# Edge sums of two groups turned in one block, the first bias as a matmul row, and one of four scale operations of the norm on ScalarE

## The chip, the cores and the metric

The kernel runs on one core of a Trainium2 chip. The metric is the device time of one launch in microseconds (us); the median of several runs is what counts. TensorE (PE) does the matmuls, VectorE (DVE) and ScalarE (ACT) the elementwise work, GpSimd (POOL) the scatter, and SyncE (SP) issues the DMAs. TensorE's granted clock is given as a share of 2.4 GHz, so 0.50 is 1.2 GHz.

## The reference

There are 100000 nodes of 128 features and 50000 edges of 48 features, sorted by their target node. Edge features are summed per target node, joined to the node's features, sent through a three-layer network, added to the node twice, and normalized per row.

```python
agg_edge = jax.ops.segment_sum(edge_attr, r_idx, num_segments=N_NODES)
h = jax.nn.silu(jnp.concatenate([x, agg_edge], axis=1) @ W1 + b1)   # 176 -> 256
h = jax.nn.silu(h @ W2 + b2)                                        # 256 -> 256
u = x + (x + h @ W3 + b3)                                           # 256 -> 128
return (u - mean(u)) / sqrt(var(u) + 1e-5)
```

## The kernel before

The first 122 us sum the edges of each target within tiles of 125 edges on TensorE, while SP zeroes a table of node sums in HBM. GpSimd scatters the sums into that table by indirect DMAs with an add, until late in the run. Then a software pipeline runs over 200 groups of 500 nodes, written out by hand in steps: in step s each engine does its pieces of several groups in a fixed order, and semaphores join the engines. The first and last steps are unrolled, the rest is a loop of eight steps.

Every float32 factor is split into two float32r parts, `hi` (rounded) and `lo` (the rest), and a product is three matmuls: hi by hi, lo by hi, hi by lo. In step s TensorE does

- layer 1 of group s (10 matmuls of 500 columns: three with the node features and two with the edge sums for each half of 128 hidden units, lines L644 to L648),
- the turn of group s+1's edge sums (L657): four small matmuls with an identity, 126 columns each, which put the sums of 125 nodes, hi and lo beside each other (96 columns of weights), on partitions,
- layer 3 of group s-2 (6 matmuls, L600 to L602), layer 2 of group s-1 (12, L616 to L618), and the turn of the result y of group s-3 back to rows (four `transpose` calls, L629).

Edge sums come in by one DMA per group into `agg_in` [125, 4, 48], 768 contiguous bytes per partition, four slots. VectorE makes their hi part (L1005) and lo part (L1035) two steps ahead. ScalarE copies the turned block, 96 partitions by 500, from PSUM to `aggT` (L766). Layer 1 multiplies it by weights that hold W1's edge rows twice, so that hi and lo are summed in the contraction.

ScalarE in step s: x_hi of s+1 (L752); Silu of layer 1 per half with the bias `b1_col` (L760, twice); `aggT` of s+1 (L766); h1_hi (L777); Silu of layer 2 per half and its hi part (L730, L735); the copy of y to rows (L742). VectorE in step s: statistics of group s-4 (L993, four); agg_hi (L1005); the scaled rows of group s-9, `(y - mean) * rstd`, four operations of 125x128 (L1021); agg_lo (L1035); x_lo (L1042); h1_lo (L1049); y plus x (L963); h2_lo per half (L973, twice). In one step of four the norm's chain of 18 small operations on four groups begins, and in the next it ends, in pieces between these. SP in step s loads x of s+3 and the sums of s+4, and stores the output of group s-9 once VectorE has scaled it.

## Time and profile before

| | us |
|---|---|
| median of 3 runs | 1577.98 (1577.78 to 1578.86) |
| the profiled execution's own time | 1578.38 |
| its span, first to last instruction | 1576.3 |
| PE busy in the span | 1556.1 (99%) |
| DVE busy | 1373.1 (87%) |
| ACT busy | 1268.7 (80%) |
| mean granted TensorE clock | 0.995 |

The span is 2.1 us shorter than the execution's own time, which is the one that compares with the median. A matmul's row gives its start and a duration that overlaps the next one's, so on TensorE the distance between two starts tells what an instruction costs, and not its duration.

### The profile page before, as it was taken

The page shows a single profiled execution, that of the slowest core. Times are in us where ns is not written, and L with a number is a line of the kernel's source. Part 1 is how long each engine was busy: PE and PEld are TensorE (multiplying, and loading weights), DVE is VectorE, ACT ScalarE, POOL GpSimd, SP SyncE. Part 2 cuts the span into 40 slices and gives each one's busy share as a digit, 9 for nine tenths or more (in the row PEclk, how much of TensorE's full clock was granted, in tenths as well). Part 3 has the DMA queues.
Part 4 walks back from the last instruction along what each step waited for, and adds up shares of the span by engine and source line. Part 5 has one row for each costly group of instructions (what it writes and reads, how often), then busy time and mean ns, then how long its engine had stood idle before and what let it go on. Part 6 is the DMA issues. An engine that isn't in the chain of part 4 may idle for free.

```text
span 1576.3 us, 35405 instructions
## 1 busy us (share of the span) xinstructions
PE 1556.1 (99%) x8172; PEld 1325.2 (84%) x8172; DVE 1373.1 (87%) x4032; ACT 1268.7 (80%) x2173; POOL 987.2 (63%) x558
## 2 busy tenths in 40 slices
PE   9999999999999999999999999999999999999996
PEld 8998888888888888888888888888888888888884
DVE  6666899899999998998998989899989898888886
ACT  3337888888888888888888888888888888888886
POOL 6247888887888888888888888887888700000001
PEclk9999999999999999999999999999999999999997
DMA  9954344444454444454445444545444423232322
GB/s 302 335 167 90 51 98 89 99 90 99 89 97 92 96 91 97 89 100 89 96 93 97 92 96 89 99 90 97 93 95 91 98 80 90 79 89 82 89 70 76
DMA packets 264354, 163.17 MB, mean 104 GB/s; under 512 B 173553, under 2 KB 231542, under 8 KB 264322
## 3 DMA queue, kind: packets, MB, share of 16 engines
q1 hardware_dynamic: 97922, 152.28, 33.6%
q0 software_dynamic: 166400, 10.51, 13.1%
q8 instruction: 15, 0.25, 0.1%
q14 instruction: 17, 0.14, 0.0%
HBM read 81.66 MB, written 80.19 MB: 103 GB/s over the span
## 4 chain that ended last, share of the span: by engine, by line
PE 98%; ACT 1%; DVE 1%; DMA 0%; issue 0%; ACTq 0%; SPq 0%; DVEq 0%
PE bank L618 11%; PE bank L616 11%; PE bank L617 11%; PE bank L600 6%; PE bank L644 6%; PE bank L647 6%; PE bank L646 6%; PE bank L648 6%; PE bank L602 6%; PE bank L601 6%; PE bank L645 6%; PE bank L629 6%; PE bank L544 5%; PE bank L657 4%; PE bank L520 2%; ACT y_rows L791 0%
## 5 line engine op out<-in xcount | busy, mean ns | idle before, releaser
L484 POOL DMA_INDIRECT node_sums<-sums_out,rows_out x400 | 898.3, 2246 | 211.6 <-issue 208.8
L730 ACT ACTIVATE h<-bank,b_col 128x500 f32<-128x500 f32 x400 | 271.4, 678 | 197.1 <-PE bank L618 196.8
L973 DVE TENSOR_TENSOR h_lo<-h,h_hi 128x500 fp32r<-128x500 f32 x400 | 271.8, 680 | 139.9 <-ACT h_hi L735 139.0
L618 PE MATMUL bank<-h_hi,w_lo 128*128 128x500 f32 x800 | 311.4, 389 | 0.0
L616 PE MATMUL bank<-h_hi,w_hi 128*128 128x500 f32 x800 | 311.2, 389 | 0.0
L617 PE MATMUL bank<-h_lo,w_hi 128*128 128x500 f32 x800 | 309.9, 387 | 0.0
L735 ACT ACTIVATE h_hi<-h 128x500 fp32r<-128x500 f32 x400 | 249.1, 623 | 17.9 <-ACT h L730 4.2
L760 ACT ACTIVATE h<-bank,b_col 128x500 f32<-128x500 f32 x400 | 248.0, 673 | 2.6 <-PE bank L648 1.9
L1049 DVE TENSOR_TENSOR h_lo<-h,h_hi 128x1000 fp32r<-128x1000 f32 x200 | 240.7, 1203 | 8.6 <-ACT h_hi L777 8.2
L1021 DVE TENSOR_SCALAR out_rows<-y_rows,mean,rstd 125x128 f32<-125x128 f32 x764 | 245.5, 377 | 0.0
L777 ACT ACTIVATE h_hi<-h 128x1000 fp32r<-128x1000 f32 x200 | 208.2, 1041 | 0.0
L502 POOL TENSOR_SCALAR y_rows<-y_rows,mean,rstd 125x128 f32<-125x128 f32 x8 | 6.6, 853 | 300.9 <-DVE rstd L945 300.9
L993 DVE BATCH_NORM_STATS2 stats<-y_rows 125x6 f32<-125x128 f32 x784 | 181.9, 281 | 0.0
L618 PEld LDWEIGHTS bank<-h_hi,w_lo 128*128 128x128 f32 x800 | 150.2, 188 | 31.3
L617 PEld LDWEIGHTS bank<-h_lo,w_hi 128*128 128x128 f32 x800 | 150.2, 188 | 31.1
L616 PEld LDWEIGHTS bank<-h_hi,w_hi 128*128 128x128 f32 x800 | 150.1, 188 | 30.7
L644 PE MATMUL bank<-x_hi,w1x_hi 128*128 128x500 f32 x400 | 173.0, 433 | 1.7 <-issue 1.0
L600 PE MATMUL bank<-h_hi,w_hi 128*128 128x500 f32 x400 | 165.9, 415 | 2.2 <-DVE yT L963 2.2
L647 PE MATMUL bank<-aggT,w1e_hi 96*128 96x500 f32 x400 | 157.4, 393 | 0.0
L646 PE MATMUL bank<-x_hi,w1x_lo 128*128 128x500 f32 x400 | 156.3, 391 | 0.0
L602 PE MATMUL bank<-h_hi,w_lo 128*128 128x500 f32 x400 | 155.9, 390 | 0.0
L648 PE MATMUL bank<-aggT,w1e_lo 96*128 96x500 f32 x400 | 155.5, 389 | 0.0
(111 smaller groups left out, 2867.8 us busy)
## 6 DMA issues: line engine op xcount, KB each, us to landing
x_in<-xT SPq DMA_DIRECT2D x200, 250.0 KB, 4.7
out<-out_rows SPq DMA_DIRECT2D x192, 250.0 KB
node_sums<-out_rows SPq DMA_DIRECT2D x30, 625.0 KB, 8.4
agg_in<-node_sums SPq DMA_DIRECT2D x200, 93.8 KB
edges<-edge_rows SPq DMA_DIRECT2D x50, 196.0 KB, 6.0
node_sums<-sums_out,rows_out POOLq DMA_INDIRECT x400, 4.8
out<-y_rows SPq DMA_DIRECT2D x8, 240.0 KB
yT<-target_rows SPq DMA_DIRECT2D x2, 195.3 KB
```

The source lines that it names most:

```text
L484: nc.gpsimd.indirect_dma_start(table, bass.IndirectOffsetOnAxis(ap=rows_out[:, b, u:u + 1], axis=0), sums_out[:, b, u, :], None, bounds_ch ...
L600: nc.tensor.matmul(o, w3_hi[:, t, :], h2_hi[:, d, t, :], start=(t == 0), stop=False)
L602: last = nc.tensor.matmul(o, w3_lo[:, t, :], h2_hi[:, d, t, :], start=False, stop=(t == HALVES - 1))
L616: nc.tensor.matmul(o, w2_hi[:, t, cols], h1_hi[:, d, t, :], start=(t == 0), stop=False)
L617: nc.tensor.matmul(o, w2_hi[:, t, cols], h1_lo[:, d, t, :], start=False, stop=False)
L618: last = nc.tensor.matmul(o, w2_lo[:, t, cols], h1_hi[:, d, t, :], start=False, stop=(t == HALVES - 1))
L644: nc.tensor.matmul(o, w1x_hi[:, cols], x_hi[:, d, :], start=True, stop=False)
L646: nc.tensor.matmul(o, w1x_lo[:, cols], x_hi[:, d, :], start=False, stop=False)
L647: nc.tensor.matmul(o, w1e_hi[:, cols], aggT[:, d, :], start=False, stop=False)
L648: nc.tensor.matmul(o, w1e_lo[:, cols], aggT[:, d, :], start=False, stop=True)\
L730: nc.scalar.activation(h2[:, m, :], l2_ps[m][:, 0:GROUP], ACT.Silu, bias=b2_col[:, m:m + 1]).then_inc(h2_ready, 1)
L973: nc.vector.tensor_tensor(h2_lo[:, d, m, :], h2[:, m, :], h2_hi[:, d, m, :].bitcast(F32), ALU.subtract).then_inc(h2_lo_ready, 1)
```

## The change

- **Turn.** The edge sums of two groups land side by side in `agg_in` [125, 2, 4, 128]: the even group in columns 0 to 47, the odd one in 64 to 111, the rest zero. Each group still has its own DMA, now with a step of 512 bytes between pieces of 192 bytes in a partition. In every second step (odd s) TensorE turns groups s+1 and s+2 together by four float32 `transpose` calls of 128 columns of weights and 125 columns. The two operations that split the sums ahead of the turn (L1005, L1035 of before) and the float32r identity are gone.
- **Split behind the turn.** ScalarE copies a group's 48 partitions from PSUM to `aggT` as hi; VectorE then subtracts this from PSUM and writes the lo part to the other 48 partitions (a new operation of 48x500). `aggT` has 112 rows instead of 96: 0 to 47, 64 to 111, and between them rows of ones.
- **Bias.** `b1` is a row of the weights of layer 1 opposite a row of ones. The Silu of both halves is one operation over two PSUM banks, 128x1000, without a bias. It waits for both halves of layer 1; before, each half was waited for by itself.
- **Scale.** The fourth of the four scale operations of a group goes to ScalarE as `rstd * y + shift`, after h1_hi; VectorE makes `shift = -mean * rstd` once for four groups. The store waits for both engines.
- GpSimd clears the edge weights, `agg_in` and `aggT` at the start (three memsets more).

```diff
@@ PE
                 if s.has(0):
                     pe.wait_ge(x_lo_ready, s.done(0))
                     pe.wait_ge(aggT_ready, s.done(0))
...
+                    if s.has(-1):
+                        pe.wait_ge(h1_ready, s.done(-1))
                     for m in range(HALVES):
-                        if s.has(-1):
-                            pe.wait_ge(h1_ready, s.done(-1, per=2, plus=m + 1))
...
-                if s.has(1):
-                    pe.wait_ge(agg_split, s.done(1))
+                if s.has(1) and s.slot(1, 2) == 0:
+                    for k in (1, 2):
+                        pe.wait_ge(agg_landed[s.slot(k, AGG_RING)], s.landed(k, AGG_RING))
                     if s.has(0):
                         pe.wait_ge(aggT_ready, s.done(0))
                     for j in range(NODES_J):
-                        last = nc.tensor.matmul(
-                            aggT_ps[0:2 * EDGE_DIM, j * TURNED:(j + 1) * TURNED],
-                            agg_hl[:, d, j, :, :].rearrange("p h c -> p (h c)"),
-                            ident_r[:], start=True, stop=True)
+                        last = nc.tensor.transpose(
+                            aggT_ps[0:2 * TURN_ROWS, j * NODES_P:(j + 1) * NODES_P],
+                            agg_in[:, s.slot(1, AGG_RING) // 2, j, :], ident[0:NODES_P, 0:NODES_P])
@@ ACT
-                    for m in range(HALVES):
-                        act.wait_ge(l1_done, s.done(0, per=2, plus=m + 1))
-                        nc.scalar.activation(h1[:, m, :], l1_ps[m][:, 0:GROUP], ACT.Silu,
-                                             bias=b1_col[:, m:m + 1]).then_inc(h1_ready, 1)
+                    act.wait_ge(l1_done, s.done(0, per=2))
+                    nc.scalar.activation(h1[:], l1_both[:, :, 0:GROUP], ACT.Silu).then_inc(h1_ready, 1)
                 if s.has(1):
-                    act.wait_ge(aggT_done, s.done(1))
...
+                    act.wait_ge(aggT_done, s.pairs(1))
...
+                    rows = HIGH if d else LOW
+                    nc.scalar.activation(aggT[rows, d, :], aggT_ps[rows, 0:GROUP], ACT.Copy).then_inc(agg_hi_ready, 1)
...
+                if s.has(-LAG):
+                    act.wait_ge(shift_ready, s.ring_no * (RING // NORM_BATCH) + ((s.off - LAG) // NORM_BATCH + 1))
+                    if s.has(-LAG - OUT_RING):
+                        act.wait_ge(out_stored[s.slot(-LAG, OUT_RING)], s.landed(-LAG - OUT_RING, OUT_RING))
+                    q, first = s.slot(-LAG) // NORM_BATCH, s.slot(-LAG, NORM_BATCH) * NODES_J
+                    for j in range(SCALED_BY_DVE, NODES_J):
+                        ins = nc.scalar.activation(out_rows[0:NODES_P, s.slot(-LAG, OUT_RING), j, :],
+                                                   y_rows[:, s.slot(-LAG), j, :], ACT.Identity,
+                                                   bias=shift[:, q, first + j:first + j + 1],
+                                                   scale=rstd[:, q, first + j:first + j + 1])
+                    ins.then_inc(act_scaled, 1)
@@ DVE
-                    nc.vector.tensor_copy(agg_hl[:, d, :, 0, :], agg_in[:, s.slot(2, AGG_RING), :, :])\
-                        .then_inc(agg_hi_ready, 1)
...
-                    nc.vector.tensor_tensor(agg_hl[:, d, :, 1, :], agg_in[:, s.slot(2, AGG_RING), :, :],
-                                            agg_hl[:, d, :, 0, :].bitcast(F32), ALU.subtract).then_inc(agg_split, 1)
...
+                if s.has(1):
+                    hi, lo = (HIGH, LOW) if d else (LOW, HIGH)
+                    dve.wait_ge(agg_hi_ready, s.done(1))
+                    nc.vector.tensor_tensor(aggT[lo, d, :], aggT_ps[hi, 0:GROUP], aggT[hi, d, :].bitcast(F32),
+                                            ALU.subtract).then_inc(aggT_ready, 1)
@@ SP
-                        sp.wait_ge(agg_split, s.done(4 - AGG_RING))
+                        sp.wait_ge(aggT_done, s.pairs(4 - AGG_RING))
...
+                    sp.wait_ge(act_scaled, s.done(-LAG))
```

TensorE's order behind layer 1 in a step before (L657 is the turn of edge sums, L600 to L602 layer 3):

```order
L648 MATMUL bank<-aggT,w1e_lo 128x500
L657 MATMUL bank<-ident_r,agg_hl 96x126 x4
L600 MATMUL bank<-h_hi,w_hi 128x500
L601 MATMUL bank<-h_lo,w_hi 128x500
L602 MATMUL bank<-h_hi,w_lo 128x500
```

And now in an even step and, behind the line of dots, in the odd one that follows (L664 is the last matmul of a half of layer 1, L614 to L616 layer 3, L673 the turn):

```order
L664 MATMUL bank<-aggT,w1e_lo 128x500
L614 MATMUL bank<-h_hi,w_hi 128x500
L615 MATMUL bank<-h_lo,w_hi 128x500
...
L664 MATMUL bank<-aggT,w1e_lo 128x500
L673 MATMUL bank<-ident,agg_in 128x125 x4
L614 MATMUL bank<-h_hi,w_hi 128x500
L615 MATMUL bank<-h_lo,w_hi 128x500
```

The turn has left every second step, and has 128 columns of weights in place of 96. ScalarE's order in a step before, from the copy of y on:

```order
L742 ACTIVATE y_rows<-bank 125x512
L752 ACTIVATE x_hi<-x_in 128x500
L760 ACTIVATE h<-bank,b_col 128x500 x2
L766 ACTIVATE aggT<-bank 96x500
L777 ACTIVATE h_hi<-h 128x1000
L730 ACTIVATE h<-bank,b_col 128x500
```

And now:

```order
L757 ACTIVATE y_rows<-bank 125x512
L767 ACTIVATE x_hi<-x_in 128x500
L774 ACTIVATE h<-l_both 128x1000
L782 ACTIVATE aggT<-bank 48x500
L789 ACTIVATE h_hi<-h 128x1000
L799 ACTIVATE out_rows<-y_rows,shift,rstd 125x128
L745 ACTIVATE h<-bank,b_col 128x500
```

Two Silus became one, and a scale operation stands between h1_hi and the Silu of layer 2 (L745). VectorE's order in a step without the norm's chain, before:

```order
L993 BN_STATS stats<-y_rows 125x6 x4
L1005 CAST agg_hl<-agg_in 125x4x48
L1021 TENSOR_SCALAR out_rows<-y_rows,mean,rstd 125x128 x4
L1035 TENSOR_TENSOR agg_hl<-agg_in,agg_hl 125x4x48
L1042 TENSOR_TENSOR x_lo<-x_in,x_hi 128x500
L1049 TENSOR_TENSOR h_lo<-h,h_hi 128x1000
L963 SCALAR_TENSOR_TENSOR yT<-bank,b_half,x_in 128x500
L973 TENSOR_TENSOR h_lo<-h,h_hi 128x500 x2
```

And now:

```order
L1025 BN_STATS stats<-y_rows 125x6 x4
L1045 TENSOR_SCALAR out_rows<-y_rows,mean,rstd 125x128 x3
L1060 TENSOR_TENSOR x_lo<-x_in,x_hi 128x500
L1071 TENSOR_TENSOR aggT<-bank,aggT 48x500
L1077 TENSOR_TENSOR h_lo<-h,h_hi 128x1000
L992 SCALAR_TENSOR_TENSOR yT<-bank,b_half,x_in 128x500
L1002 TENSOR_TENSOR h_lo<-h,h_hi 128x500 x2
```

The split of the sums has moved from two steps ahead of layer 1 to the step just ahead of it, between x_lo and h1_lo, and layer 1 of the next group waits for it.

## Rows read from the trace of the kernel before

**Rows 1.** The page: busy time of each engine, share, instructions.

```profile
...
PE 1556.1 (99%) x8172; PEld 1325.2 (84%) x8172; DVE 1373.1 (87%) x4032; ACT 1268.7 (80%) x2173; POOL 987.2 (63%) x558
...
```

**Rows 2.** Timeline of PE, steady step: start us, us, engine, line, operation, shapes, count.

```profile
...
799.73 0.47 PE L644 MATMUL bank<-x_hi,w1x_hi 128*128 128x500 f32 x1
...
806.32 0.39 PE L618 MATMUL bank<-h_hi,w_lo 128*128 128x500 f32 x1
806.54 0.60 PE L629 MATMUL bank<-ident,yT 128*125 128x128 f32 x4
806.90 0.48 PE L644 MATMUL bank<-x_hi,w1x_hi 128*128 128x500 f32 x1
807.22 0.39 PE L645 MATMUL bank<-x_lo,w1x_hi 128*128 128x500 f32 x1
...
```

**Rows 3.** Timeline of PE, last step of the pipeline, which has no turn of edge sums.

```profile
...
1545.07 0.47 PE L644 MATMUL bank<-x_hi,w1x_hi 128*128 128x500 f32 x1
...
1547.20 0.39 PE L648 MATMUL bank<-aggT,w1e_lo 96*128 96x500 f32 x1
...
1547.65 0.39 PE L601 MATMUL bank<-h_lo,w_hi 128*128 128x500 f32 x1
...
1551.87 0.47 PE L616 MATMUL bank<-h_hi,w_hi 128*128 128x500 f32 x1
...
```

**Rows 4.** Groups of PE by line: count, busy us, mean ns, idle us before.

```profile
...
L629 PE MATMUL bank<-ident,yT 128*125 128x128 f32 x800 | 120.9, 274 | 0.8 <-ACT y_rows L742 0.8
L657 PE MATMUL bank<-ident_r,agg_hl 125*96 125x126 f32 x800 | 95.4, 242 | 0.0
...
L513 PE MATMUL bank<-ident 128*128 128x128 f32 x24 | 5.0, 400 | 2.4 <-POOL ident L391 2.4
...
```

**Rows 5.** Timeline of PE, first steps; in brackets idle before and releaser.

```profile
...
123.24 0.53 PE L657 MATMUL bank<-ident_r,agg_hl 125*96 125x126 f32 x4
124.53 0.47 PE L644 MATMUL bank<-x_hi,w1x_hi 128*128 128x500 f32 x1 [0.76 <-ACT aggT L766]
...
128.34 0.47 PE L644 MATMUL bank<-x_hi,w1x_hi 128*128 128x500 f32 x1 [0.97 <-issue]
...
```

**Rows 6.** Timeline of ACT, the steady step of Rows 2.

```profile
...
801.80 1.24 ACT L760 ACTIVATE h<-bank,b_col 128x500 f32<-128x500 f32 x2
802.92 0.58 ACT L766 ACTIVATE aggT<-bank 96x500 fp32r<-96x500 f32 x1
803.40 1.04 ACT L777 ACTIVATE h_hi<-h 128x1000 fp32r<-128x1000 f32 x1
805.44 0.68 ACT L730 ACTIVATE h<-bank,b_col 128x500 f32<-128x500 f32 x1 [1.00 <-PE bank L618]
...
```

**Rows 7.** Timeline of ACT, the scale operations of the last groups.

```profile
...
1564.20 3.17 ACT L791 ACTIVATE y_rows<-y_rows,shift,rstd 125x128 f32<-125x128 f32 x8
...
```

**Rows 8.** Timeline of DVE, the steady step of Rows 2.

```profile
...
804.64 0.66 DVE L1042 TENSOR_TENSOR x_lo<-x_in,x_hi 128x500 fp32r<-128x500 f32 x1
...
805.31 1.18 DVE L1049 TENSOR_TENSOR h_lo<-h,h_hi 128x1000 fp32r<-128x1000 f32 x1
...
806.50 0.72 DVE L963 SCALAR_TENSOR_TENSOR yT<-bank,b_half,x_in 128x500 f32<-128x500 f32 x1
...
```

**Rows 9.** Waits: who waited for whom, us in total, times, longest us.

```profile
...
DVE h_lo L973 <- ACT h_hi L735: 139.0, 284, 0.6
...
PE bank L600 <- DVE yT L963: 2.2, 1, 2.2
...
```

**Rows 10.** Timeline of SP, the load of group 2's edge sums.

```profile
...
121.62 0.31 SPq L354 DMA_DIRECT2D agg_in<-node_sums  x1
...
```

**Rows 11.** Timeline of DVE, the first use of group 2's edge sums.

```profile
...
124.94 0.30 DVE L1005 CAST agg_hl<-agg_in 125x192 fp32r<-125x192 f32 x1 [0.70 <-DMA agg_in<-node_sums]
...
```

**Rows 12.** The page's DMA issues: count, median us to landing.

```profile
...
node_sums<-sums_out,rows_out POOLq DMA_INDIRECT x400, 4.8
...
```

**Rows 13.** Stretch near the end: us, busy by engine; then clock, DMA.

```profile
...
1560.00:1562.00 2.00, 1.70 (x7) 1.23 (x5) 1.11 (x4) 0.26 (x1) 2.00 (x4) 0.50 0.12 45
...
```

More of the change, by code:

```diff
@@ L215, in build_gnn @@
         zeros = out_rows[:].rearrange("p g j c -> p (g j c)")
[L218 removed]
+        l1_both = ctx.enter_context(nc.psum_tensor("l1_both", [128, HALVES, 512], F32))
+        bank = [l1_both[:, 0, :], l1_both[:, 1, :]]
+        bank += [ctx.enter_context(nc.psum_tensor(f"bank{i}", [128, 512], F32)) for i in range(2, 8)]
         l1_ps, l2_ps = bank[0:2], bank[2:4]
@@ L638, in step @@
                     pe.wait_ge(aggT_ready, s.done(0))
+                    if not s.in_loop and s.group(0) == 0:
+                        pe.wait_ge(ones_made, 1)
+                    if s.has(-1):
+                        pe.wait_ge(h1_ready, s.done(-1))
                     for m in range(HALVES):
                         cols = slice(m * 128, (m + 1) * 128)
-                        if s.has(-1):
-                            pe.wait_ge(h1_ready, s.done(-1, per=2, plus=m + 1))
                         o = l1_ps[m][:, 0:GROUP]
@@ L786, in _ @@
                 copy_y(s)
+            before = last // NORM_BATCH
             for ready, g in ((1, 0), (1, 2), (2, 4), (2, 5), (3, 6)):
-                act.wait_ge(shift_ready, ready)
+                act.wait_ge(shift_ready, before + ready)
                 for j in range(NODES_J):
@@ L946, in chain_op, with shift_rows @@
                 ins.then_inc(done, 1)
+            def shift_rows(q, cols, done, count):
+                dve.wait_ge(done, count)
+                nc.vector.scalar_tensor_tensor(shift[:, q, cols], mean[:, q, cols], -1.0, rstd[:, q, cols],
+                                               ALU.mult, ALU.mult).then_inc(shift_ready, 1)
             def norm_op(s, lag, k):
@@ L980, in step @@
                 second_half = s.off % NORM_BATCH == 0 and s.has(-5)
+                if second_half and s.has(-5 - RING):
+                    dve.wait_ge(act_scaled, s.done(-5 - RING))
                 def norm_part(k1, k2):
@@ L1018, in step @@
                                     * NORM_OPS)
-                    for j in range(NODES_J):
+                    for j in range(SCALED_BY_DVE):
                         k = s.slot(-LAG, NORM_BATCH) * NODES_J + j
@@ L1111, in _ @@
             row_stats(last + 5)
+            dve.wait_ge(act_scaled, held)
             row_stats(last + 6, then=[(a_op, j) for j in range(NODES_J)])
```

83 lines of the change are left out of this document (39 added, 44 removed).

## The prediction

> **What bounds the kernel now.** I read the page's busy times first: TensorE is busy for 1556.1 of 1576.3 us, VectorE and ScalarE are well below it [rows 1]. A busy TensorE can still wait in small pieces, so the waits come next. TensorE's longest wait in the whole run is one of 2.2 us near the end, while VectorE waits 139.0 us and ScalarE 1.00 us in the step shown, both for work that TensorE or ScalarE has not yet finished [rows 6, 9]. So in the steady pipeline a step lasts as long as TensorE's instructions take one behind the other, and the change is worth what it does to that sum, as long as nothing else comes to need more than a step. The timeline of TensorE gives the sum: from one layer 1 to the next is 806.90 - 799.73 = 7.17 us [rows 2]. The last step of the pipeline has no group whose edge sums are still to be turned; from its layer 1 (1545.07) to the next matmul behind the turn of y (1551.87) is 6.80 us, with all other matmuls in it [rows 3].
>
> **What the change does to TensorE.** The old turn of edge sums costs 7.17 - 6.80 = 0.37 us a step. Its four matmuls are one record each, and there are 800 in the run, so 200 turns [rows 4]. The new turn does not occur in the trace, but the turn of y is the same call with nearly the same size: four float32 transposes, 125 columns of weights where the new ones have 128, and 128 columns moved where the new ones have 125. It stands between a matmul that starts at 806.32 and one at 807.22, 0.90 us apart [rows 2]; the same two distances without a turn between are 1547.20 to 1547.65, 0.45 us [rows 3]. So it costs 0.45 us. As bounds of the new turn I take 0.37 us, the old turn with its 96 columns of weights, and 1.67 us, four times a plain float32 matmul of 128x128: 12 such calls at the start of the kernel left 24 records in 5.0 us, 0.42 us a call [rows 4]. I take 0.45: it is the same call, and leaves one record per call, as 800 for 200 turns of y show.
>
> Two steps now last 6.80 + 6.80 + 0.45 = 14.05 us in place of 14.34, 7.02 us each. The weights of layer 1 get 112 rows in place of 96, which I count at nothing: a matmul on 96 rows (L648) and one on 128 (L601) both take 0.39 us [rows 3].
>
> **What the change does to ScalarE.** In the step shown it idles 1.00 us before the Silu of layer 2 [rows 6], so its work is 6.17 us a step. Two Silus of 500 columns take 802.92 - 801.80 = 1.12 us, the copy of 1000 columns 1.04 us [rows 6]; one Silu of 1000 columns lies between, I take 1.08. Eight scale operations take 3.17 us [rows 7], so one 0.40. Sum: 6.17 - 0.04 + 0.40 = 6.53, against 7.02.
>
> What matters more is the time at which things fall, since the Silu now waits for both halves. I count from the start of layer 1. Its last matmul starts at 1547.20 - 1545.07 = 2.13 and takes 0.39, so the Silu runs from 2.55 to 3.63, the next copy (distance 0.48, duration 0.58) writes the hi part of the sums by 4.21, h1_hi ends at 5.15 and the scale at 5.55. The Silu of layer 2 began at 805.44 - 799.73 = 5.71 in a step with the old turn, so TensorE lets it go at 5.34 in a step without a turn and at 5.79 in one with the new one. In even steps ScalarE comes 0.21 us late to it, in odd ones 0.24 us early. From there to the next Silu of layer 1 it needs 801.80 + 7.17 - 805.44 = 3.53 us, so in the even step it is there at 9.08, and layer 1 is done at 6.80 + 2.55 = 9.35. The lag is made up in each step.
>
> **What it does to VectorE.** Layer 1 of the next group now waits for the lo part. The nearest row to the new operation is the add that also reads PSUM, 0.72 us for 128x500 [rows 8]; less would be 0.66, the subtraction from SBUF. Before, x_lo began at 804.64 - 799.73 = 4.91 and h1_lo at 5.58 [rows 8]. Even if VectorE were no earlier than that, the lo part would be ready at 5.58 + 0.72 = 6.30, and TensorE asks for it at 6.80 at the earliest. In fact two splits of 192 columns and one scale of 128 columns ahead of it are gone, which I count at nothing. Behind it wait h1_lo, the add and the split of h2. h1_lo would end at 5.58 + 0.72 + 1.18 = 7.5, and layer 2 of the next step begins behind 16 matmuls of some 0.23, at 10.5; the last has the 139.0 us of waiting [rows 9], 0.7 us a step, to give.
>
> **What it does to the loads.** A load of edge sums is issued behind the store, which now waits until ScalarE's scale at 5.55; the odd group is needed three steps later at 2.4. That leaves 21.1 - 5.55 + 2.4 = 17.9 us. Group 2's load was issued at 121.62 and held VectorE until 124.94, so it took 3.3 us [rows 10, 11]. It had 125 pieces of 768 bytes and now has 500 of 192. Bounds: 3.3 us, and four times that, 13.3. Both fit, so I count nothing; without that cover each microsecond too much costs a third of one per step. The Trainium skill, page DMA: Bandwidth & Descriptors, section Specifications, sets 512 bytes as the smallest transfer for full rate and says that below it the engine reads, modifies and writes. No row here shows what this does to a plain load; by the rows the sum stays, by the rule it is the fourth rival below.
>
> **What the start costs.** The first layer 1 waits for the copy of the first turn (0.76 us of idle) [rows 5]; now VectorE's 0.72 stands behind that copy, so it starts at 125.25 in place of 124.53. For the second the chain is: 125.25 + 2.52 for layer 1, 1.08 Silu, 0.58 copy, 0.72 subtraction, some 0.05 of handing over, 130.2. Before, it began at 128.34 [rows 5]. So 1.9 us are lost, once. From the third group on layer 2 or more stands between two layers 1 and hides this chain. The three memsets on GpSimd lie ahead of a scatter that waits for the table, and I count them at nothing.
>
> **Sum.** Behind the second layer 1 come 198 turns of 0.37 = 73.3 us before, and 99 of 0.45 = 44.6 us now. That is 28.7 us less, 26.8 with the start. The profiled execution took 1578.38 us, 0.4 above the median of 1577.98: 1578.38 - 26.8 = 1551.6, or 1551 beside the median.
>
> **Rivals.**
> 1. *TensorE's clock falls at the start.* Between its first and second layer 1 TensorE would idle for some 2.4 us. The only wait of that size, 2.2 us before layer 3 near the end [rows 9], was followed by a granted clock of 0.50, the level of 1.2 GHz [rows 13]. Against it: at the end there was little work on both sides of the gap. At most the half clock lasts as long as from 1560 to the end of the span, 16 us, and costs 8: 1559.
> 2. *A new turn costs no more than an old one*, since it has as many matmuls: 99 times 0.37 saved, less 1.9, is 34.7 us, 1543. Against it: the turn of y.
> 3. *ScalarE becomes the bound.* It decides from 7.02 us of work a step on, 0.49 above my sum; if the scale and the merged Silu together take 0.6 us more than I say, a step lasts 7.13 and the time is 1551 + 198 x 0.11 = 1573. Against it: both have rows near them.
> 4. *The loads come late*, the rival on the other side. The scatter moves 125 pieces of 192 bytes in 4.8 us from issue to landing [rows 12]. Were a load of 500 such pieces to take four times that, 19.2 us, it would miss the 17.9, and three steps less 3.15 would have to hold it: 7.45 a step, 0.43 more than 7.02, 85 us, 1636. It slows the kernel from a landing of 18.4 us on, where a step is back at 7.17. Against it: the scatter adds in HBM, and four times the pieces need not take four times as long. The Trainium skill's rule on transfers below 512 bytes (same page and section) speaks for it.
> 5. *The new transposes run as plain float32 matmuls*: 99 x (1.67 - 0.74) = 92 us more, and 1.9: 1672. It would decide from 0.72 us a turn on. Only the warm-up rows speak for it.
>
> **How the numbers follow.** Chances: the forecast 0.76, rival 1 0.10, rival 2 0.03, rival 3 0.05, rivals 4 and 5 0.03 each. The range reaches from rival 2 to rival 1, 1543 to 1560, and leaves out 3, 4 and 5. A measurement of this kernel tells some 0.2%, 3.2 us, from no change. Faster: the forecast, rivals 1 and 2 and most of 3, 0.92. Slower: rivals 4 and 5, 0.06. The same: the rest of rival 3, 0.02.
>
> **What would show it.** On TensorE: steps of 6.80 and 7.25 us in turn, no idle before layer 1 from the third group on, a turn in every second step. On ScalarE: one Silu of 1.1 us, a scale of 0.4 us, and idle time before the Silu of layer 2 in odd steps only. On VectorE: an operation of 48x500 of 0.7 us that ends well before layer 1. At the start: the second layer 1 at 130.2 us, the clock at 1.00 behind it. Idle time before layer 1 or the turn in the steady steps, released by the subtraction or by a load, would make the prediction wrong, and so would odd steps of more than 7.5 us.

## The result: 1.6 per cent faster, 1552.79 us

The changed kernel takes 1552.79 us (median of 4 runs, 1551.59 to 1554.44) beside 1578.42 (1577.78 to 1578.94) for the kernel before on the same chip: ratio 0.984, 95% interval 0.982 to 0.986. The forecast was 1551 us with a range of 1543 to 1560. The profiled execution took 1554.44 us with a span of 1552.6; it is the longest of the four.

The first row of the profile after, busy time by engine, answers to [rows 1]:

```profile
...
PE 1528.1 (98%) x7772; PEld 1298.9 (84%) x7772; DVE 1400.5 (90%) x3688; ACT 1336.1 (86%) x2164; POOL 947.8 (61%) x561
...
```

TensorE has 28 us less to do and VectorE and ScalarE have more, 27 and 67 us; TensorE is still the busiest. The timeline of TensorE in two steps that follow each other, as in [rows 2, 3] (start, us, engine, line, operation, shapes, count; layer 1 begins at each L660 shown, L673 is the new turn):

```profile
...
813.10 0.47 PE L660 MATMUL l_both<-x_hi,w1x_hi 128*128 128x500 f32 x1
...
819.88 0.47 PE L660 MATMUL l_both<-x_hi,w1x_hi 128*128 128x500 f32 x1
...
822.23 0.59 PE L673 MATMUL bank<-ident,agg_in 125*128 125x125 f32 x4
822.58 0.47 PE L614 MATMUL bank<-h_hi,w_hi 128*128 128x500 f32 x1
...
827.10 0.47 PE L660 MATMUL l_both<-x_hi,w1x_hi 128*128 128x500 f32 x1
...
```

The step without a turn takes 819.88 - 813.10 = 6.78 us, the one with a turn 7.22: 14.00 for the pair, where it was 14.34. The new turn costs 0.44 us; by the same count the old one cost 7.17 - 6.78 = 0.39.

From the third group on, the whole run can be split with three rows. The first is the start of the third group's layer 1 before; the next two are the start of the third and of the last group's layer 1 after. The last group's layer 1 of before is in [rows 3].

```profile
...
133.78 0.39 PE L644 MATMUL bank<-x_hi,w1x_hi 128*128 128x500 f32 x1
...
```

```profile
...
139.77 0.39 PE L660 MATMUL l_both<-x_hi,w1x_hi 128*128 128x500 f32 x1
...
1521.16 0.47 PE L660 MATMUL l_both<-x_hi,w1x_hi 128*128 128x500 f32 x1
...
```

Between them lie 1545.07 - 133.78 = 1411.29 us before and 1381.39 after: 29.9 less in 197 steps. The start is 6.0 us longer, and what follows the last layer 1 takes 31.2 and 31.4. So 29.9 - 6.0 - 0.2 = 23.7, the difference of the two spans.

**The start.** TensorE's first wait for the one-hot spread (L535), the first turn, and the first two layers 1 after; in brackets the idle time before and what ended it:

```profile
...
9.24 0.72 PE L535 MATMUL l_both<-h_lo,h_hi 128*125 128x500 f32 x2 [1.84 <-DVE h_lo L831]
...
125.74 0.59 PE L673 MATMUL bank<-ident,agg_in 125*128 125x125 f32 x4
127.75 0.46 PE L660 MATMUL l_both<-x_hi,w1x_hi 128*128 128x500 f32 x1 [1.42 <-issue]
...
132.71 0.72 PE L660 MATMUL l_both<-x_hi,w1x_hi 128*128 128x500 f32 x1 [2.46 <-DVE aggT L1071]
...
```

The first turn was at 123.24 [rows 5] and is now at 125.74: 2.5 us are lost before any node is worked on. From there to layer 1 it takes 2.01 us in place of 1.29, and from the first layer 1 to the second 4.96 in place of 3.81. From the second to the third it takes 7.06 in place of 133.78 - 128.34 = 5.44. In sum 2.5 + 0.7 + 1.15 + 1.6 = 6.0. The last of these is the clock: in the run with an extra turn, told below, the clock stays at 1.00 here and the same distance is 5.50. Two stretches of 4 us behind the second layer 1, after (us, busy time and number of PE, PEld, DVE, ACT, POOL; then granted clock, DMA share, GB/s):

```profile
...
130.00:134.00 4.00, 1.54 (x5) 1.13 (x4) 1.69 (x2) 3.14 (x4) 0.82 (x2) 0.84 0.71 164
134.00:138.00 4.00, 4.00 (x17) 3.24 (x16) 0.78 (x2) 1.13 (x2) 3.69 (x2) 0.73 0.14 9
...
```

TensorE had idled for 2.46 us. Its matmuls of 500 columns then took 0.62 us in place of 0.39 for 3.4 us (to 136.1), the level of 1.2 GHz, and came back to 2.4.

The first 2.5 us begin on VectorE, which has to make two casts before TensorE can spread the targets. Its timeline at the start, after, two casts of 50x1000; the two casts of the kernel before (L802, L805) took 0.69 and 0.70 us:

```profile
...
4.64 1.93 DVE L827 CAST h_lo<-yT 50x1000 fp32r<-50x1000 int32 x1 [4.64 <-DMA yT<-target_rows]
6.61 1.37 DVE L830 CAST h_lo<-yT 50x1000 fp32r<-50x1000 int32 x1
...
```

GpSimd at the same time: a clear that both kernels have (L415) and two of the new ones:

```profile
...
4.05 1.09 POOL L415 MEMSET x_in<- 1x1200 f32 x1
5.09 0.94 POOL L416 MEMSET agg_in<- 125x1024 f32 x1
5.99 1.45 POOL L417 MEMSET aggT<- 112x1000 f32 x1
...
```

The first cast starts while the older clear still runs and ends at 6.57, 0.6 us after the third clear has begun; the second cast is stretched as well. The first spread, which needs both, begins at 9.24 in place of 7.62. The Trainium skill, page SBUF — State Buffer, section Who interferes with whom, says that VectorE and GpSimd share a pair of ports, that a cast can hold it, and that whichever of the two issues second is blocked until the first is done. The trace agrees: in this execution and in six of the experiments below with the clears in this place the cast starts between 4.64 and 5.16 and ends at 6.56 or 6.57 each time, 0.69 after some 5.9, about where the first of the new clears ends; a cast merely slowed down would end later when it starts later.

The later spread is 1.6 of the 2.5 us. The rest goes with the clock once more, which fell behind TensorE's wait of 1.84 us for the spread (same columns as above):

```profile
...
10.00:13.00 3.00, 3.00 (x11) 2.10 (x11) 2.85 (x5) 0.72 (x3) 0.00 (x0) 0.50 1.02 337
...
```

In the second execution of the changed kernel, told below, the clock is 1.00 in this stretch, and the first turn comes at 124.74, 1.5 us later than before instead of 2.5.

**ScalarE and VectorE in the steady steps.** ScalarE in a step with a turn, after (L774 the merged Silu, L782 the copy, L799 the scale, L745 the Silu of layer 2), to hold against [rows 6]:

```profile
...
808.43 1.01 ACT L774 ACTIVATE h<-l_both 128x1000 f32<-128x1000 f32 x1 [0.34 <-PE l_both L664]
809.33 0.57 ACT L782 ACTIVATE aggT<-bank 48x500 fp32r<-48x500 f32 x1
809.80 1.03 ACT L789 ACTIVATE h_hi<-h 128x1000 fp32r<-128x1000 f32 x1
810.73 0.48 ACT L799 ACTIVATE out_rows<-y_rows,shift,rstd 125x128 f32<-125x128 f32 x1
811.58 0.68 ACT L745 ACTIVATE h<-bank,b_col 128x500 f32<-128x500 f32 x1 [0.37 <-PE bank L632]
...
```

The waits after (who waited for whom, us in total, times, longest), against [rows 9]:

```profile
...
ACT h L774 <- PE l_both L664: 54.6, 139, 3.4
ACT h L745 <- PE bank L632: 36.3, 99, 0.8
DVE h_lo L1002 <- ACT h_hi L750: 35.2, 81, 0.7
...
PE l_both L660 <- DVE aggT L1071: 2.5, 1, 2.5
...
```

ScalarE waits before the Silu of layer 2 in 99 steps, those with a turn. VectorE's wait for the hi part of h2 has shrunk from 139.0 to 35.2 us: it has much less to give than before. The list names TensorE's wait for the new lo part once, at the start. It hides some more, since a matmul's recorded end overlaps the next. Of the 99 even steps, 12 take 6.87 to 7.22 us in place of 6.78, 3.1 us too much in sum; I call these late. One of them on TensorE (turn of y L643, layer 1 L660):

```profile
...
433.83 0.47 PE L660 MATMUL l_both<-x_hi,w1x_hi 128*128 128x500 f32 x1
...
440.25 0.60 PE L643 MATMUL bank<-ident,yT 128*125 128x128 f32 x4
440.88 0.46 PE L660 MATMUL l_both<-x_hi,w1x_hi 128*128 128x500 f32 x1
...
```

Layer 1 follows the turn of y after 0.63 us, where it is 0.35 elsewhere. VectorE in the same step, up to the lo part (L1071), with operations of the norm ahead of it:

```profile
...
434.76 0.50 DVE L959 TENSOR_SCALAR st<-st 125x16 int32<-125x16 int32 x1
...
437.35 0.34 DVE L1045 TENSOR_SCALAR out_rows<-y_rows,mean,rstd 125x128 f32<-125x128 f32 x1
437.61 0.47 DVE L966 SCALAR_TENSOR_TENSOR st<-st 125x16 f32<-125x16 f32 x1
...
438.35 0.53 DVE L1045 TENSOR_SCALAR out_rows<-y_rows,mean,rstd 125x128 f32<-125x128 f32 x1
...
438.99 0.18 DVE L966 SCALAR_TENSOR_TENSOR st<-st 125x16 f32<-125x16 f32 x1
...
440.09 0.68 DVE L1071 TENSOR_TENSOR aggT<-bank,aggT 48x500 fp32r<-48x500 f32 x1
...
```

GpSimd's copies of the scatter at that time:

```profile
...
437.51 1.27 POOL L482 COPY sums_out<-edges 125x384 f32 x1
438.00 0.91 POOL L485 COPY rows_out<-scatter_rows 125x8 int32 x1
...
```

L1071 ends at 440.77 and layer 1 starts at 440.88: TensorE waits for it. It had no idle time ahead of it; VectorE was busy all through the step. Beside the copies L966 takes 0.47 us in place of 0.18, and one L1045 0.53 in place of 0.34. Beside the scatter's own instruction (L499) small operations are stretched too: L959 at 434.76 takes 0.50 us, and 0.16 in the steps in which GpSimd does nothing beside it. This is the step in four that also carries the end of the norm's chain and the shift. In a step of the other kind L1071 ended at 817.98, 1.9 us before its layer 1 (819.88).

What the copies add can be read within this one execution. In 48 steps of this kind, from the ninth step on, L1071 ends 6.90 us after the step's layer 1 (median of the 16 in which a copy starts 2.9 to 10.5 us before the next layer 1) or 6.19 us after it (the other 32). An even step of 6.78 us needs it by some 6.68, since layer 1 starts 0.1 us behind it at the earliest. All 12 late steps are among the 16, and none comes after the scatter's end.

**The loads.** The row of SyncE's queue on the page, packets, MB and share of 16 engines, before and after:

```profile
...
q1 hardware_dynamic: 97922, 152.28, 33.6%
...
```

```profile
...
q1 hardware_dynamic: 172780, 152.28, 36.2%
...
```

74,858 packets more took 0.362 x 1552.6 - 0.336 x 1576.3 = 32 us more of all engines, 0.16 us a load, and no engine waited for such a load. The cover is smaller than the 17.9 us of the prediction, though. This load of an odd group, and the turn that needs it, lie 14.06 us apart:

```profile
...
822.17 0.86 SPq L365 DMA_DIRECT2D agg_in<-node_sums  x1
...
836.23 0.59 PE L673 MATMUL bank<-ident,agg_in 125*128 125x125 f32 x4
...
```

The store ahead of it was issued at 818.95, 5.85 us after layer 1 (5.55 forecast), but SyncE issues the load only 3.2 us behind the store, a load of x between them. When a load of sums lands the trace does not show.

### The profile page after: what moved, and what is told of

The parts are those of the page before. It is cut to its first block, busy times and chain, and to the rows that moved or that the text cites. A ratio compares the mean times of both kernels' runs of the same rounds, so it can differ in the third digit from the quotient of the medians.

```text
span 1552.6 us, 34297 instructions
## 1 busy us (share of the span) xinstructions
PE 1528.1 (98%) x7772; PEld 1298.9 (84%) x7772; DVE 1400.5 (90%) x3688; ACT 1336.1 (86%) x2164; POOL 947.8 (61%) x561
## 4 chain that ended last, share of the span: by engine, by line
PE 97%; DVE 1%; ACT 1%; issue 0%; DMA 0%; ACTq 0%; SPq 0%; DVEq 0%
PE bank L630 11%; PE bank L631 11%; PE bank L632 11%; PE l_both L660 6%; PE l_both L663 6%; PE bank L614 6%; PE l_both L664 6%; PE l_both L661 6%; PE bank L615 6%; PE l_both L662 6%; PE bank L616 6%; PE bank L643 6%; PE bank L559 5%; PE bank L673 3%; PE l_both L535 1%; PE bank L535 1%
## 5 line engine op out<-in xcount | busy, mean ns | idle before, releaser
L499 POOL DMA_INDIRECT node_sums<-sums_out,rows_out x400 | 858.1, 2145 | 228.1 <-issue 223.1
L631 PE MATMUL bank<-h_lo,w_hi 128*128 128x500 f32 x800 | 311.2, 389 | 0.0
L632 PE MATMUL bank<-h_hi,w_lo 128*128 128x500 f32 x800 | 310.6, 388 | 0.0
L745 ACT ACTIVATE h<-bank,b_col 128x500 f32<-128x500 f32 x400 | 270.0, 675 | 41.1 <-PE bank L632 36.3
L1002 DVE TENSOR_TENSOR h_lo<-h,h_hi 128x500 fp32r<-128x500 f32 x400 | 265.1, 682 | 37.5 <-ACT h_hi L750 35.2
L774 ACT ACTIVATE h<-l_both 128x1000 f32<-128x1000 f32 x200 | 201.8, 1009 | 61.5 <-PE l_both L664 54.6
L1045 DVE TENSOR_SCALAR out_rows<-y_rows,mean,rstd 125x128 f32<-125x128 f32 x573 | 195.8, 403 | 0.0
L660 PE MATMUL l_both<-x_hi,w1x_hi 128*128 128x500 f32 x400 | 172.6, 432 | 4.3 <-DVE aggT L1071 2.5
L614 PE MATMUL bank<-h_hi,w_hi 128*128 128x500 f32 x400 | 163.7, 409 | 2.4 <-DVE yT L992 2.2
L1071 DVE TENSOR_TENSOR aggT<-bank,aggT 48x500 fp32r<-48x500 f32 x200 | 135.2, 676 | 24.7 <-ACT aggT L782 19.7
L663 PE MATMUL l_both<-aggT,w1e_hi 112*128 112x500 f32 x400 | 157.1, 393 | 0.0
L615 PE MATMUL bank<-h_lo,w_hi 128*128 128x500 f32 x400 | 155.9, 390 | 0.0
L664 PE MATMUL l_both<-aggT,w1e_lo 112*128 112x500 f32 x400 | 155.8, 389 | 0.0
```

The lines of the kernel that those rows point to most:

```text
L499: nc.gpsimd.indirect_dma_start(table, bass.IndirectOffsetOnAxis(ap=rows_out[:, b, u:u + 1], axis=0), sums_out[:, b, u, :], None, bounds_ch ...
L614: nc.tensor.matmul(o, w3_hi[:, t, :], h2_hi[:, d, t, :], start=(t == 0), stop=False)
L615: nc.tensor.matmul(o, w3_hi[:, t, :], h2_lo[:, d, t, :], start=False, stop=False)
L631: nc.tensor.matmul(o, w2_hi[:, t, cols], h1_lo[:, d, t, :], start=False, stop=False)
L632: last = nc.tensor.matmul(o, w2_lo[:, t, cols], h1_hi[:, d, t, :], start=False, stop=(t == HALVES - 1))
L660: nc.tensor.matmul(o, w1x_hi[:, cols], x_hi[:, d, :], start=True, stop=False)
```

## The experiments

Eleven kernels were run. Eight of them stand beside the kernel before at 1578.17 or 1578.34 us. The last three told here were on another chip, where it takes 1581.65 (1579.58 to 1583.32), so these are compared by their ratio. Steps are counted on TensorE from layer 1 to layer 1, 193 of them from the seventh group's to the last; in the changed kernel their mean is 7.015 us.

**The changed kernel again** (no edit).

> The changed kernel once more, on the same chip as the three below, to compare them with. In its first profile VectorE's two casts at the start took 1.93 and 1.37 us (0.69 and 0.70 before) and TensorE's clock was 0.73 to 0.84 from 130 to 138 us. First theory: the stretched casts come from this kernel's order and are there again, while the fall of the clock behind the start is a matter of the execution; the times lie between 1551 and 1555. Second theory (both are an accident of one execution): casts of 0.7 us, and a first turn at 123.3 us instead of 125.7.

It took 1553.82 us (1550.92 to 1555.99), ratio 0.985 (0.983 to 0.986). The casts took 1.71 and 1.37 us, the first turn came at 124.74, the mean step was 7.015 us, and 12 even steps were late again. The fall of the clock behind the second layer 1, expected to be a matter of the execution, was there again: 0.66 from 134 to 138 us, behind the same idle time of 2.46 us. The fall behind the first spread was not.

**An extra turn in the even steps**, of data that lies ready, into a bank that nobody reads:

```diff
+                elif s.has(1):
+                    for j in range(NODES_J):
+                        nc.tensor.transpose(bank[7][:, j * NODES_P:(j + 1) * NODES_P],
+                                            w2_raw[0:NODES_P, 0, 0:2 * TURN_ROWS], ident[0:NODES_P, 0:NODES_P])
```

> In every even step TensorE makes four more transposes of the same size, of constant data and into a PSUM bank that nobody reads. First theory (a step lasts as long as TensorE's instructions; the turn costs 0.44 us): even steps of 7.22 like the odd ones, 99 x 0.44 = 43 us more, 1594 to 1597. Rival (VectorE or ScalarE set the step now, TensorE has slack): less than 10 us more.

It took 1591.18 us (1589.47 to 1593.61), ratio 1.008 (1.006 to 1.009). Every step is now 7.2 us long, 7.211 in the mean, so one turn costs 0.43 us on the path. The time rises by 38 us, 5 less than expected; some 3 of these are that no step is late any more, since an even step leaves VectorE the 0.43 us too. This confirms the main term: a turn is paid in full, and saving 99 of them is the gain.

**The turn left out in the loop** (88 of 100 turns; the edge sums of those groups are not the new ones):

```diff
-                    for j in range(NODES_J):
+                    if s.in_loop:
+                        pe.sem_inc(aggT_done, 1)
+                    for j in range(0 if s.in_loop else NODES_J):
```

> The turn is left out in the loop (88 of 100 turns), layer 1 takes what is in the bank, so the edge sums of those groups are wrong. First theory: 88 x 0.44 = 39 us less if TensorE still sets the step everywhere, 1514; since VectorE's work in two of four steps comes near 6.8 us, up to 15 us of this may be lost, 1514 to 1529. Rival (VectorE or ScalarE set the step already): 1545 or more.

It took 1529.84 us (1527.68 to 1531.11), ratio 0.970 (0.968 to 0.971), 23 to 24 us under the changed kernel where 39, less up to 15, were expected. Only 128 of 193 steps are 6.8 us long; the mean is 6.887. VectorE's wait for h2's hi part goes down once more, from 35.2 us in the changed kernel to this (waits, this experiment):

```profile
...
DVE h_lo L1005 <- ACT h_hi L753: 23.6, 57, 0.7
...
```

TensorE's loads of the weights of layer 3 now wait for VectorE's split of h2 (L1005) 48 times, 17.3 us in sum, which the changed kernel's list does not have. So VectorE is the next bound, near 6.9 us a step: of the 39 us taken from TensorE here, some 60 per cent came back.

**All four scale operations on VectorE**, the scale on ScalarE gone (VectorE still makes the shift):

```diff
-SCALED_BY_DVE = NODES_J - 1
+SCALED_BY_DVE = NODES_J
...
-                    for j in range(SCALED_BY_DVE, NODES_J):
-                        ins = nc.scalar.activation(out_rows[0:NODES_P, s.slot(-LAG, OUT_RING), j, :],
```

> VectorE makes all four scale operations again, ScalarE none. First theory (TensorE sets the step, VectorE is the next engine and its margin in even steps is used up in every fourth step): 0.26 us more on VectorE makes the lo part late in more even steps, 5 to 15 us more, 1558 to 1568. Rival A (the move is worth nothing): 1553. Rival B (the relief of VectorE is what made the kernel faster): 1570 or more.

It took 1554.98 us (1552.60 to 1557.21), ratio 0.985 (0.983 to 0.986): the same as the changed kernel within the spread. Its mean step is 7.032 us against 7.015, 3 us over the run, with 19 late even steps in place of 12. My first theory had this the right way, but its 5 to 15 us fell. The move of one scale is worth some 3 us.

**A Silu for each half of layer 1**, both still behind the same step:

```diff
-                    act.wait_ge(l1_done, s.done(0, per=2))
-                    nc.scalar.activation(h1[:], l1_both[:, :, 0:GROUP], ACT.Silu).then_inc(h1_ready, 1)
+                    for m in range(HALVES):
+                        act.wait_ge(l1_done, s.done(0, per=2, plus=m + 1))
+                        ins = nc.scalar.activation(h1[:, m, :], l1_ps[m][:, 0:GROUP], ACT.Silu)
+                    ins.then_inc(h1_ready, 1)
```

> The Silu of layer 1 per half again, each waiting for its own half; the bias stays a row of the matmul. First theory (ScalarE has some 0.5 us of idle time a step): the same within 2 us, 1551 to 1555. Rival (the merged Silu is part of the gain): 5 us or more lost.

It took 1551.58 us (1550.63 to 1553.49), ratio 0.983 (0.982 to 0.985): no difference that can be told. The merged Silu, which the bias row makes possible, buys no time here. What was not expected is that no even step is late (97 of 6.8 us, mean 7.000). GpSimd's copies still fall into the same steps. One of these steps, with layer 1 at its two ends, the copy and the lo part:

```profile
...
404.46 0.47 PE L660 MATMUL l_both<-x_hi,w1x_hi 128*128 128x500 f32 x1
...
407.90 1.27 POOL L482 COPY sums_out<-edges 125x384 f32 x1
...
410.48 0.68 DVE L1073 TENSOR_TENSOR aggT<-bank,aggT 48x500 fp32r<-48x500 f32 x1
...
411.26 0.46 PE L660 MATMUL l_both<-x_hi,w1x_hi 128*128 128x500 f32 x1
...
```

The copy starts 3.36 us before the second layer 1, as in the late step shown above (3.37), but the lo part ends 6.70 us after the first layer 1 and not 6.94, which is just in time.

**The clears later**, behind GpSimd's split of the weights:

```diff
-            nc.gpsimd.memset(agg_in[:], 0.0).then_inc(agg_cleared, 1)
-            nc.gpsimd.memset(aggT[:].bitcast(F32), 1.0).then_inc(ones_made, 1)
...
+            nc.gpsimd.memset(agg_in[:], 0.0).then_inc(agg_cleared, 1)
+            nc.gpsimd.memset(aggT[:].bitcast(F32), 1.0).then_inc(ones_made, 1)
             pool.wait_ge(flags_done, 1)
```

> The two clears of agg_in and aggT stand behind the split of the weights in GpSimd's queue, instead of beside VectorE's first casts. First theory (GpSimd's clears slow VectorE's casts, TensorE waits 1.8 us for them and works at a lower clock behind): casts of 0.7 us again, the first chunk 1.6 us and the first turn 2.5 us earlier (123.3), the time 1550.3, 2.5 less than the changed kernel. Rival (the casts are slow because the loads of the start are changed): no difference, 1552.8.

It took 1551.18 us (1550.17 to 1552.12), ratio 0.983 (0.981 to 0.984), 2.6 us under the changed kernel beside it, with runs of the two that overlap. VectorE's casts in it:

```profile
...
4.78 0.89 DVE L827 CAST h_lo<-yT 50x1000 fp32r<-50x1000 int32 x1 [4.78 <-DMA yT<-target_rows]
5.70 0.73 DVE L830 CAST h_lo<-yT 50x1000 fp32r<-50x1000 int32 x1
...
```

They have nearly their old length back; the first still starts while the older clear runs, to 5.13. The first turn comes at 123.20, as before the change (123.24). That the clears stretch the casts is shown; what this costs in the time is tested once more by the last experiment.

**Clears later, and in the even steps ScalarE copies the hi part ahead of its Silu**:

```diff
+                if s.slot(1, 2) == 1:
+                    copy_agg(s)
                 if s.has(0):
...
                     nc.scalar.activation(h1[:], l1_both[:, :, 0:GROUP], ACT.Silu).then_inc(h1_ready, 1)
+                if s.slot(1, 2) == 0:
+                    copy_agg(s)
```

> As e2, and in even steps ScalarE copies the next (odd) group's hi part ahead of the Silu, since its turn was done a step before. First theory (the chain Silu, copy, subtraction costs the wait of 2.46 us before the second layer 1; the late even steps of the steady part come from the same place in ScalarE's and VectorE's order): the second layer 1 follows the first by some 3.7 us in place of 4.96, no fall of the clock behind it, the time 1.3 to 3 us under e2. Rival (the start chain is hidden or replaced by another wait): the same as e2 within 0.7 us.

It took 1546.10 us (1545.56 to 1546.88), ratio 0.980 (0.978 to 0.981), 5.1 us under the one with the clears alone. The first three groups' layer 1 on TensorE, and the stretch behind the second:

```profile
...
125.39 0.47 PE L660 MATMUL l_both<-x_hi,w1x_hi 128*128 128x500 f32 x1 [1.42 <-issue]
...
129.11 0.46 PE L660 MATMUL l_both<-x_hi,w1x_hi 128*128 128x500 f32 x1 [1.19 <-ACT h L785]
...
134.60 0.39 PE L660 MATMUL l_both<-x_hi,w1x_hi 128*128 128x500 f32 x1
...
```

```profile
...
130.00:134.00 4.00, 4.00 (x22) 3.33 (x21) 2.46 (x3) 2.83 (x5) 1.20 (x1) 1.00 0.66 118
...
```

The second layer 1 comes 3.72 us behind the first in place of 4.96; after a gap of 1.19 us in place of 2.46 the clock stays at 1.00, and the third follows after 5.49 in place of 7.06. The start is thus 2.5 us shorter than with the clears alone (there the third layer 1 is at 137.09). This was expected at 1.3 to 3. The rest comes from the steps, 7.002 us in the mean against 7.017: one even step is late (7.19 us) where the one with the clears alone has 10. The first theory had named the place of the late steps, but its 1.3 to 3 us for the whole was too little.

**The same, with the last two operations of the norm's chain and the shift behind the lo part**:

```diff
-                norm_part(4, 7)
-                norm_part(5, 8)
+                norm_part(4, None)
+                norm_part(5, None)
...
                                             ALU.subtract).then_inc(aggT_ready, 1)
+                norm_part(None, 7)
+                norm_part(None, 8)
```

> As e7, and the last two operations of the norm's chain and the shift stand behind the lo part of the edge sums on VectorE. First theory (in every fourth step the norm's chain together with GpSimd's copies makes the lo part late, 13 steps of 6.87 to 7.22 us where 6.78 would do, 3 us in sum): no even step over 6.85 us, the time 0.5 to 3 us under e7. Rival (the late steps have another cause, such as the loads): the same as e7, late steps still there.

It took 1545.57 us (1544.80 to 1546.68), ratio 0.979 (0.978 to 0.981), mean step 7.000: the same as the one before it, whose steps had next to nothing left to win. As expected no even step is late (three odd ones take 7.30 to 7.34 us instead). In the steps with a copy the lo part now ends 6.18 us after layer 1 in the median, where it is 6.70 in the one before: the norm's operations ahead of it are part of what makes it late.

**Copy ahead, clears later and a Silu for each half, for which TensorE waits half by half**:

```diff
                     for m in range(HALVES):
                         cols = slice(m * 128, (m + 1) * 128)
+                        if s.has(-1):
+                            pe.wait_ge(h1_ready, s.done(-1, per=2, plus=m + 1))
```

> Clears late, copy ahead in even steps, and the Silu of layer 1 per half again, with a wait of TensorE for each half. First theory (the version with the copy ahead has no late step left, its steady steps are TensorE's sum of 6.78 and 7.22; what is left is the start): the second layer 1 comes up to 0.5 us earlier after the first, the steady steps stay as they are, 1545 to 1546. Rival (the merged Silu costs something in every step): steps shorter than 6.78 and 7.22 in the mean, 3 us or more under 1546.

It took 1550.83 us (1549.51 to 1552.45), ratio 0.981 (0.980 to 0.982): not better than copy ahead without it (0.980), and not the 1545 to 1546 that was expected. The second layer 1 comes 2.4 us behind the first, but the third 7.25 behind it in place of 5.49, so nothing is gained at the start. The mean step is 7.016 us, and 15 even steps are late, with a Silu for each half. So a Silu for each half does not by itself keep the steps in time. The lo part ends no later here than with copy ahead alone (6.71 and 6.70 us after layer 1, medians of the steps with a copy), but TensorE starts layer 1 0.24 us behind it in place of 0.10. Why it does is open; the edit there has TensorE wait for each Silu inside layer 1.

**GpSimd's copies of the sums left out in the scatter's loop** (the changed kernel otherwise; the sums that are scattered are not the new ones):

```diff
-                nc.gpsimd.tensor_copy(sums_out[:, b, :, :], edges[0:EDGE_TILE, bass.ds(c * CHUNK, CHUNK), 0:EDGE_DIM])\
-                    .then_inc(copied_out, 1)
+                if isinstance(c, int):
...
+                else:
+                    pool.sem_inc(copied_out, 1)
```

> The changed kernel without GpSimd's copy of the edge sums in the scatter's loop, so the scatter adds the same sums again and again and the output is not the reference's. First theory (the late even steps need three things: the end of the norm's chain, GpSimd's copies beside VectorE, and the merged Silu that puts ScalarE and with it VectorE later): with most of the copies gone few or no even steps over 6.85 us, mean step 7.00 in place of 7.015, up to 3 us under the changed kernel. Rival (GpSimd has no part in it): as many late even steps as before, the same time.

It took 1551.02 us (1548.68 to 1551.91), ratio 0.980 (0.979 to 0.982). One even step is late (6.88 us) where the changed kernel has 12, and the mean step is 6.999, 3 us over the run. So the copies make nearly all of the late steps. They are not enough: five copies of the changed kernel start 3.4 us before layer 1, and all five steps are late; with split Silus alone nine start there and with copy ahead five, and none of these steps is late. What differs is how early VectorE comes to the lo part. In the steps with a copy it ends 6.90 us after layer 1 in the changed kernel, and 6.69 and 6.70 in these two (medians), where some 6.68 is in time. In both VectorE has waited less for ScalarE: its waits before the lo part and the split of h1 are 39.5 us in 100 waits in the changed kernel, 12.4 in 15 with split Silus and 18.2 in 48 with copy ahead. As far as these runs show, a late step of the changed kernel takes the three things that the first theory named: the end of the norm's chain, a copy, and a VectorE that ScalarE has put later.

**The kernel before with the two clears** in the place where the changed kernel has them:

```diff
             nc.gpsimd.memset(below[:], -1.0).then_inc(pool_setup, 1)
+            nc.gpsimd.memset(agg_in[:], 0.0).then_inc(agg_cleared, 1)
+            nc.gpsimd.memset(aggT[:].bitcast(F32), 1.0).then_inc(ones_made, 1)
```

> The kernel before with one edit: GpSimd clears agg_in and aggT at the place where the changed kernel does. First theory (GpSimd's clears slow VectorE's casts, whatever the rest of the kernel): casts of some 1.5 to 1.9 and 1.4 us in place of 0.69 and 0.70, the first turn 1.5 to 2.5 us later than 123.24, the time 1.5 to 2.6 us over the kernel before. Rival (the loads of the start are to blame): casts of 0.7 us, no difference.

It took 1581.20 us (1578.78 to 1584.43, 11 runs) beside 1581.65: ratio 1.000 (0.999 to 1.001). Its casts, and TensorE's wait for what follows them:

```profile
...
5.63 1.35 DVE L808 CAST h_lo<-yT 50x1000 fp32r<-50x1000 int32 x1 [5.63 <-DMA yT<-target_rows]
7.01 0.73 DVE L811 CAST h_lo<-yT 50x1000 fp32r<-50x1000 int32 x1
...
```

```profile
...
PE bank L524 <- DVE h_lo L812: 2.0, 1, 2.0
...
```

One cast is stretched (the clears are smaller here and the second ends in time), TensorE waits 2.0 us in place of 0.21, and the first turn is at 125.49. Its clock falls as well, 0.54 from 10 to 13 us, and again behind an idle time of 2.14 us before the second layer 1; the third layer 1 is at 138.77, 5.0 us later than in the profile of the kernel before, which is from another chip (133.78). Yet beside the kernel before on its own chip the time does not rise. On this chip no profile of the kernel before was taken, so it is not known where its first turn is and whether its clock falls. What the clears cost in time, up to the 2.6 us above or nothing, is not settled.

## Why the prediction was right, and where it missed

The time, the sign and the mechanism were right: TensorE's sum sets the time, the turn is paid in full there, and 99 turns of float32 over two groups cost less than 198 of one. Point by point:

- **Old and new turn.** 0.37 and 0.45 us were forecast; 0.39 and 0.44 were measured, the second also by the extra turn (0.43). Copying the price of the turn of y, the same call, was the right choice out of bounds of 0.37 to 1.67. The pair is 14.00 where 14.05 was forecast. These small differences add up: without late steps the run would have gained 33.0 us in its steps for the forecast 28.7; with them it gained 29.9. The rival of plain float32 (1672) is out, and so is the rival of the old price (1543), though the turn came out between the two.
- **ScalarE.** The merged Silu takes 1.01 us (1.08 forecast), the scale 0.48 (0.40). It waits before the Silu of layer 2 in the odd steps only, as forecast. The third rival is out.
- **VectorE.** The lo operation takes 0.68 us (0.72). "An operation of 48x500 of 0.7 us that ends well before layer 1" failed: in 12 of the 99 even steps it ends 0.1 us before a layer 1 that it holds up. That is a wait before layer 1 released by the subtraction, which the prediction itself named as a sign of being wrong. The working took its order from a step with idle time on VectorE and did not go through the step in four that carries the end of the norm's chain, beside GpSimd's copies. The price was 3.1 us.
- **Loads.** No wait for them was seen, so the fourth rival is out. Its margin was too wide: the prediction put the load right behind the store, but 3.2 us pass between them, and 17.9 us of cover were 14.1. A landing of 13.3 us, the upper bound, would just have fitted. The Trainium skill, page DMA: Bandwidth & Descriptors, section Specifications, has full rate only from 512 bytes on. No run here shows by how much the pieces of 192 bytes are slower one by one; the queue's time rose by 0.16 us a load over all engines.
- **Start.** 1.9 us were forecast, 6.0 came. The chains from the first turn to the first layer 1 (2.01) and on to the second (4.95 forecast, 4.96 measured) were right to 0.01 us as sums; their parts were each off by up to 0.08 us, one against the other. Two terms were not right. "The three memsets on GpSimd [...] I count them at nothing" left out who works beside them: the casts became 1.9 us longer and the first turn came 2.5 us later, 1.6 of these being the later first spread and the rest going with a fall of the clock behind it, which no term and no rival had. And "the clock at 1.00 behind it" failed: the first rival, with 0.10, came on top of the forecast for 3.4 us of half clock, 1.6 us of time and not 8. It is no rival to the sum but a term of it. With copy ahead, and a gap of 1.19 us, the clock does not fall. The prediction's reason for this rival misread one thing: the 2.2 us near the end were not TensorE's longest wait nor the only one of that size, as [rows 4] show one of 2.4 us; it lies ahead of TensorE's first instruction and has no bearing on the sum.

In the profiled execution the turns gave 4.3 us more than forecast, the late steps took 3.1 and the start 4.1 more than forecast. They stay inside the range because the start is paid once and the late steps are few; that they cancel in part, so that the time came out within 2 us, is luck. Of the three parts of the change one, the turn of two groups, carries the gain; undoing the merged Silu or the moved scale, each by itself, changes the time by some 3 us at most.

The best version is the one with later clears and copy ahead: 1546.10 us, 0.980 of the time before and 7 to 8 us under the changed kernel's two medians. The one with the norm's operations moved as well (1545.57) can't be told from it.

## What to carry to other kernels

In a kernel whose busiest engine never waits, price an edit by the instructions it takes from that engine, and take the price of an instruction that is new from the nearest call of the same kind. Then go through the heaviest step of the next engine, not a typical one, since a wait that is hidden in three steps of four still shows in the fourth. Clears added to a start look free on their own engine; ask which engine works beside them, and what waits for it.

## What the runs showed of the hardware

- A clear on GpSimd held back a VectorE cast of 50x1000 from 0.69 to as much as 1.93 us; the cast's end (6.56 to 6.57) did not move with its start (4.64 to 5.16).
- Beside GpSimd's copies and its scatter instruction, VectorE's operations of 125x16 took 0.5 us and in a few cases 0.6, in place of 0.16 to 0.19.
- A gap of 2.46 us on TensorE before the second layer 1 went with 3.4 us at 1.2 GHz in all six executions that had it; one of 1.19 us did not, in two. In between it differed: one of 2.04 us did (split Silus), one of 2.03 did not (extra turn). At the first spread the clock fell behind a wait of 1.10 us (all scales on VectorE) and not behind one of 1.69 (turn left out). So the length of the gap alone did not decide.
- Four float32 turns of 125x128 cost 0.43 to 0.44 us on the path, hardly more than the four of 125x96 that they replace, at 0.39.
- 500 pieces of 192 bytes in place of 125 of 768 raised the queue's time by 0.16 us a load over 16 engines.
